# Adding a three-part mask with four full-height matmuls in place of two full-height and two half-height ones

### Which function is being tuned?

```python
q = (h @ Wq).reshape(bsz, q_len, NH, HD).transpose(0, 2, 1, 3)   # NH 16, HD 64
k = (kv @ Wk).reshape(bsz, k_len, NKV, HD).transpose(0, 2, 1, 3) # NKV 4
...
scores = jnp.einsum('bhqd,bhkd->bhqk', q, k) / math.sqrt(HD)
scores = scores + attention_mask          # (32, 1, 64, 64), float32
probs = jax.nn.softmax(scores.astype(jnp.float32), axis=-1).astype(q.dtype)
attn = jnp.einsum('bhqk,bhkd->bhqd', probs, v)
```

### What does the change do?

A sixth 128x128 matrix, E1, joins the constants (0/1, only rows 0 to 63 set), between E2 and the others, which move up by one. Each of the two banks now gets two matmuls over all 128 partitions, m3a with E2 and m3b with E1, the first bank's both ahead of the second's. Before, each bank got one matmul over 128 partitions (m3a), and then one over 64 partitions (m3b): rows 0 to 63 for the first bank, rows 64 to 127 for the second.

```diff
--- before.py
+++ after.py
@@ -46,8 +46,8 @@
 
 RV = {n: i for i, n in enumerate(["bo0", "bo1", "bo2", "b2", "g1", "be1", "g2", "be2", "g3", "be3", "g4", "be4"])}
 
-C_ID, C_E2, C_SA, C_SB, C_S2, C_ROPEQ, C_COS, C_SIN, C_END = 0, 128, 256, 384, 512, 640, 768, 832, 896
-NSEL = 5
+C_ID, C_E2, C_E1, C_SA, C_SB, C_S2, C_ROPEQ, C_COS, C_SIN, C_END = 0, 128, 256, 384, 512, 640, 768, 896, 960, 1024
+NSEL = 6
 NK3 = NKV * HD3
 
 RG = 4
@@ -66,6 +66,7 @@
     c[p, C_ID + p] = 1.0
     for col in range(128):
         c[p % S == col % S, C_E2 + col] = 1.0
+        c[(p < S) & (p % S == col % S), C_E1 + col] = 1.0
         c[p % 32 == col % S, C_SA + col] = 1.0
         c[p % 32 == col % S - 32, C_SB + col] = 1.0
         c[p % 32 == col // S, C_S2 + col] = 1.0
@@ -434,13 +435,13 @@
                 if ph == 1:
                     for s in range(2):
                         for r in range(RG):
-                            mm(ps[:, S_BANK[r], :], idb[rows[r], 2 + s, :],
+                            mm(ps[:, S_BANK[r], :], idb[rows[r], 3 + s, :],
                                bself[rows[r], s, :].unsqueeze(1).to_broadcast([32, NP, S]),
                                start=(s == 0), stop=False, skip_group_check=True)
                 elif ph == 2:
                     for r in range(RG):
                         two = slice(32 * r, 32 * r + 2)
-                        mm(ps[:, S_BANK[r], :], idb[two, 4, :],
+                        mm(ps[:, S_BANK[r], :], idb[two, 5, :],
                            bcross[two, TG * g:TG * g + TG, :].unsqueeze(2).to_broadcast([2, TG, 4, S]),
                            start=True, stop=False, skip_group_check=True)
                 for t in range(TG):
@@ -733,12 +734,10 @@
                 banks = [bank_of("s0", n), bank_of("s1", n)]
                 for j in range(2):
                     take_bank(f"s{j}", n)
-                    mm(banks[j], idb[:, 1, :], m3a[:, 2 * n:2 * n + 2, :].unsqueeze(1).to_broadcast([128, 4, 2, S]),
-                       start=True, stop=False, skip_group_check=True)
-                for j in range(2):
-                    rows = slice(j * S, j * S + S)
-                    mm(banks[j], idb[rows, 1, :], m3b[rows, 2 * n:2 * n + 2, :].unsqueeze(1).to_broadcast([S, 4, 2, S]),
-                       start=False, stop=False, skip_group_check=True)
+                    for e, m in enumerate((m3a, m3b)):
+                        mm(banks[j], idb[:, 1 + e, :],
+                           m[:, 2 * n:2 * n + 2, :].unsqueeze(1).to_broadcast([128, 4, 2, S]),
+                           start=(e == 0), stop=False, skip_group_check=True)
                 toks = [slice((2 * u + b) * S, (2 * u + b) * S + S) for b in range(2)]
                 for a in range(2):
                     if u == 0 and a == 0:
```

### What did one profiled run look like?

The page is one execution under the profiler, slowest core; times in us unless marked ns, Lnnn a source line. Parts: engine busy times, 40 slices in busy tenths (PEclk is TensorE's granted clock), DMA queues, the critical chain, the costliest instruction groups (busy, mean ns, idle before and its releaser), DMA issues.

```text
span 512.0 us, 17286 instructions
## 1 busy us (share of the span) xinstructions
PE 463.3 (91%) x7032; PEld 377.1 (74%) x7032; DVE 353.5 (69%) x893; ACT 306.5 (60%) x738; POOL 271.3 (53%) x331
## 2 busy tenths in 40 slices
PE   4899999999999999897767778999999999999885
PEld 4577778777787877786655567888888888878674
DVE  6778756577677777475767645869687786767542
ACT  1377777677777777757443636574656555555441
POOL 5475876679787788634343523545443445451210
PEclk9799999999999999999979988999999999999999
DMA  8950000000000000000000000000000000000000
GB/s 293 234 197 3 3 2 3 3 3 3 3 1 3 4 3 3 1 1 2 1 0 3 1 3 1 3 13 1 13 2 13 3 1 13 3 12 1 13 2 20
DMA packets 12277, 11.36 MB, mean 22 GB/s; under 512 B 5160, under 2 KB 10152, under 8 KB 12200
## 3 DMA queue, kind: packets, MB, share of 16 engines
q1 hardware_dynamic: 11624, 9.01, 6.4%
q10 hardware_dynamic: 576, 1.26, 0.7%
HBM read 9.22 MB, written 1.05 MB: 20 GB/s over the span
## 4 chain that ended last, share of the span: by engine, by line
PE 63%; issue 12%; DVE 9%; POOL 8%; ACT 6%; DMA 1%; POOLq 0%; DVEq 0%; ACTq 0%
PE ps L468 7%; PE ps L642 5%; PE ps L482 4%; PE ps L756 4%; PE ps L658 4%; PE ps L458 4%; PE ps L680 4%; PE ps L450 4%; PE ps L637 3%; PE ps L650 2%; PE ps L408 2%; PE ps L688 2%; PE ps L779 2%; PE ps L493 2%; PE ps L409 2%
## 5 line engine op out<-in xcount | busy, mean ns | idle before, releaser
L1256 DVE TENSOR_REDUCE negm<-ps 128x8 bf16<-128x512 f32 x96 | 59.6, 683 | 26.0 <-PE ps L450 26.0
L856 ACT ACTIVATE shared<-ps 128x512 f32<-128x512 f32 x96 | 57.2, 601 | 20.9 <-PE ps L468 19.1
L1643 POOL TENSOR_TENSOR rstd<-veps,neghalf 128x2 f32<-128x2 f32 x40 | 28.9, 723 | 74.1 <-DVE veps L1280 55.4
L1716 POOL TENSOR_TENSOR wide<-wide,cv 128x1024 f32<-128x1024 f32 x24 | 45.4, 1893 | 30.6 <-DVE wide L1235 30.6
L468 PE MATMUL ps<-cst,p 128*128 128x128 f32 x384 | 58.7, 276 | 0.4 <-ACT shared L856 0.4
L468 PEld LDWEIGHTS ps<-cst,p 128*128 128x128 f32 x384 | 45.2, 141 | 16.1 <-issue 9.5
L850 ACT ACTIVATE p<-ps 128x512 f32<-128x512 f32 x96 | 54.3, 596 | 4.1 <-PE ps L458 4.0
L1766 POOL TENSOR_TENSOR probs<-p,rc 128x512 f32<-128x512 f32 x32 | 33.0, 1044 | 35.1 <-DVE rc L1524 35.0
L1041 ACT ACTIVATE late<-ps 128x512 f32<-128x512 f32 x32 | 17.3, 592 | 34.1 <-PE ps L779 34.1
L658 PE MATMUL ps<-wo,late 128*128 128x128 f32 x256 | 32.7, 282 | 2.5 <-ACT late L1041 2.5
L658 PEld LDWEIGHTS ps<-wo,late 128*128 128x128 f32 x256 | 31.7, 197 | 4.1 <-issue 3.5
(11 more groups left out here) (199 smaller groups left out, 1193.2 us busy)
## 6 DMA issues: line engine op xcount, KB each, us to landing
late<-in_mask_l SPq DMA_DIRECT2D x2, 512.0 KB, 12.3
result<-x_all SPq DMA_DIRECT2D x8, 128.0 KB, 1.8
x_all<-in_x_tok SPq DMA_DIRECT2D x1, 768.0 KB, 7.4
wide<-in_ctx_t SPq DMA_DIRECT2D x1, 768.0 KB, 8.9
rv<-in_rv ACTq DMA_DIRECT2D x1, 768.0 KB, 8.1
wa<-in_wa SPq DMA_DIRECT2D x1, 512.0 KB, 10.8
w<-in_w SPq DMA_DIRECT2D x2, 256.0 KB, 7.8
wq<-in_wq SPq DMA_DIRECT2D x1, 512.0 KB, 7.5
```

Source lines behind the costliest of these rows:

```text
L856: A_(pt[:, w % 2, r, :], ring_of("p", w, r), ACT.Copy).then_inc(sm["act_pt"], 1)
L1256: V.tensor_reduce(negm[:, n % 4, :], ps[:, S_BANK[r], :].rearrange("p (a k) -> p a k", k=S), AX.X, ALU.max, negate=True).then_inc(sm["dve_ ...
L1716: P.tensor_tensor(r_op[:, w % 2, :, :], k_t[:, w % 2, :].unsqueeze(1).to_broadcast([128, 4, GT]), head_masks.unsqueeze(2).to_broadcast([12 ...
```

### How long did it take before?

| what | value |
|---|---|
| median of 3 runs | 513.77 us (511.58 to 514.31) |
| the profiled execution, its own time | 513.77 us |
| its span in the profile | 512.0 us |
| TensorE matmuls busy | 463.3 us, 91% |
| TensorE weight loads busy | 377.1 us, 74% |
| VectorE / ScalarE / GpSimd busy | 69% / 60% / 53% |
| chain that ended last: TensorE / issue / VectorE / GpSimd / ScalarE | 63% / 12% / 9% / 8% / 6% |
| mean granted TensorE clock | 0.976 |

### Did it help?

Slower: a run takes 0.64% more time than it did.

The changed kernel took 518.59 us in the median of 9 runs (515.58 to 518.98), the kernel before 513.92 us in as many (510.97 to 515.06). The ratio is 1.0064, with a 95% interval of 1.0039 to 1.0091: 3.3 us slower, between 2.0 and 4.7. The medians themselves lie 4.7 us apart, because the nine times of the changed kernel fall into two groups, four from 515.58 to 516.27 us and five from 518.59 to 518.98, and the median falls into the upper one. In another set, 12 runs against 35 of the kernel before, the same change gave 1.0053 (1.0029 to 1.0076), 2.7 us. Over all executions of which the span is on record, the mean time is 516.7 us for 46 of the changed kernel and 513.7 us for 55 of the one before, 3.0 us apart, of which 2.9 us lie in the span. Two executions of the kernel before, of 548.43 and 1156.90 us, are slow ones and are left out of every comparison here.

A forecast was written before the change was run, and what follows sets the result against it. TensorE was taken to bound the last layer; each block gains 0.22 us and saves 0.10 us, 2.0 us for 16, cut to 1.6 us for waits, giving 515.4 us, range 512.4 to 517.6.

The forecast's parts named there:

- The overlap of the pair: In each mask block, the two 64-row matmuls share 0.39 us and cost one; losing this adds 0.22 us.
- The change of tile: In each mask block, switching from 128 to 64 rows, or to 64x64 scores, adds about 0.10 us; one switch goes.
- The wait for the second bank: In each mask block, it moves behind two matmuls instead of one; the rows show no wait, so nothing is gained.
- The constants: In the first layer, off the path of the mask blocks, the wider constant and cast cost at most 0.2 us.
- Waits that swallow a part of the addition: After some mask blocks, waits absorb part of the added time, so 1.6 us is taken instead of 2.0 us.
- the sum of the blocks: Over 16 mask blocks, 0.12 or 0.13 us added in each, 2.0 us in all.

### Why was the prediction right in its direction and its mechanism, and too small in its sum?

**The main cause.** Before, the two half-height matmuls of a block, on different rows of the array and into different banks, ran side by side and together cost one pass of 512 columns. Four full-height matmuls cost four passes instead of three, 0.22 us more, and save one change of tile, 0.10 us. Between the same two points of the program, with the clock at its upper level throughout, the kernel with the old pairs takes 148.68 us, with full-height matmuls 149.91 us: 1.2 us for 11 blocks, 0.11 us each, and so 1.8 us for 16. Over the whole program the cleanest pair of executions, both at a mean granted clock of 0.977, is one with the new constants and the old pairs, 511.7 us, and one with the new constants and full-height matmuls, 513.6 us, where the first block starts within 0.02 us and the rest differs by 0.39, 1.24 and 0.25 us in the three stretches that follow: 1.9 us, of which the last stretch, with one block in it, has 0.1 us that no block explains. These 1.8 to 1.9 us are the part of the measured 3.3 us (2.0 to 4.7) which is shown; the rest is not.

**The forecast beside the measurement.** 515.4 us was forecast, 1.6 us over before, with a range of 512.4 to 517.6 us. The ratio puts the changed kernel at 517.2 us, inside that range near its upper end, and the median of its nine runs, 518.59 us, lies outside. A change of less than half a per cent was called likeliest, at 0.72; measured were 0.64% and, in a second set of runs, 0.53%, both with intervals that reach down below half a per cent.

**The overlap of the pair, forecast from equal starts: right.** With the two half-height matmuls moved apart, each behind the full-height one of its bank, the kernel took 519.39 us against 513.69 us, by the ratio 1.28% more, and their starts stood 0.31 to 0.32 us from their neighbours. With both left out it took 508.42 us, 1.0% less. The Trainium skill, TensorEngine Tiling (Array Packing), Key Properties, says that different tiles can load weights and multiply in parallel. The trace agrees: the pair shared 0.39 us.

**The change of tile, 0.10 us, one of two saved: right.** Among the four full-height matmuls the starts are 0.21 to 0.22 us apart, and 0.31 us at the one border left. With the half-height matmuls moved apart a block has four borders, and all of them showed it. The same section of the Trainium skill says that a change of the tiling mode makes the engine drain first. The trace fits: each border has 0.10 us beside it.

**The wait for the second bank, forecast as nothing: right.** Full-height matmuls with the first parts of both banks ahead of the second parts gave the same 0.86 us of chain per block and a ratio of 1.0066 (1.0037 to 1.0096).

**The constants, forecast at 0.2 us at most: right in the traces, missed in the timed runs.** At equal clock the new constants alone have a span of 511.9 us against 512.0 us. But in the timed runs they gave ratios of 1.0042 (1.0019 to 1.0064) and 1.0028 (1.0005 to 1.0051) by themselves, 2.2 and 1.4 us, both intervals above 0.2 us; a wider load alone, 128 unused columns, gave 1.0014, with an interval that reaches below 1. Added to the 1.8 us of the blocks that would be the 3.3 us measured. Against such a sum stands one comparison: full-height matmuls gave a ratio to the kernel before of 1.0054 with the old constants and of 1.0053 with the new ones. The two agree only within 1.3 us, so it rules out 2 us for the constants on top of the matmuls, and not 1 us.

**Waits that swallow a part of the addition: wrong in the main.** The sum of 2.0 us for the blocks was cut to 1.6 us. The first four blocks, where the engine also waits, gave 0.39 us in the pair of executions above and 0.32 us in another pair of equal clock (61.85 against 61.53 us), where four times 0.11 us is 0.45: about 0.1 us was taken up and not 0.4. Waits took up more in the other direction, when the third part was left out (0.25 us a block in place of 0.32).

**The step that failed: the sum of the blocks taken for the whole change, with the constants at 0.2 us and the clock equal on both sides.** The blocks alone come to 0.37%, inside the half per cent. Beyond the blocks the executions show 1.2 us more, 3.0 us on average against 1.8. Two things can move a whole execution by that much here, and the runs don't divide it between them. One is the constants, as said. The other is the clock. Two executions of the same changed kernel had spans of 511.4 and 515.2 us. Their difference of 3.8 us lies in two stretches, 2.25 us between the first and fifth mask block and 1.60 us behind the sixteenth, and in both the granted clock is what differs; in the last, sixteen matmuls took 3.64 us at a mean clock of 0.72 where they take 2.02 at 1.00. The Trainium skill, TensorE: Matmul & The Clock Gate, Part 1, says that the window by which the gate judges is free-running and isn't reset when a kernel starts, so that one kernel finds it at another point each time. The executions agree: from 5 to 20 us, the kernel with the new constants alone had a mean clock of 0.89 once and of 0.77 once.

For the clock speaks this. No execution of the kernel before, in the 55 that are compared, had a span over 514.1 us. Add the 1.9 us of the blocks and the changed kernel should end by 516.0 us; of its 46 executions 13 had spans of 516.5 us and more, with a mean clock of 0.973 where its 27 shortest (under 514.6 us) had 0.977. With the new constants alone, none of 22 was over 514.5 us. The mean clock over all executions was 0.975 for the changed kernel and 0.977 for the one before, by an estimate worth 0.9 us of work at full clock in 515 us (from 0.9751 and 0.9768); but the difference of the two means is uncertain by nearly as much as it is large. For the new constants alone it was 0.976, worth 0.2 us by the same estimate, where their spans are 1.3 us longer on average: there the clock doesn't explain it. So the cause of the missing 1.2 us stays open. None of the executions of 516.5 us and more has a trace, and nothing was tried that holds the clock up throughout.

### What carries over to other kernels?

In this kernel two matmuls on half of the rows, on different halves and into different banks, cost one pass as long as they stood side by side; apart, each cost a full pass and a change of tile on either side. Count passes and borders: here 3 passes and 2 borders against 4 passes and 1, 0.22 us for a pass of 512 columns and 0.10 us for a border. A difference below one per cent in a kernel whose TensorE clock falls in places can't be read from the span of one execution: cut both traces at the same instructions, and compare the stretches in which the granted clock is the same.

### What was not expected of the hardware?

Two executions of one kernel differ by 3.8 us of 511 with no instruction changed, in the stretches where the granted clock differs; the same waits of 0.83 and 1.29 us ended once in a clock of 1.00 and once in one of 0.72. And a kernel that differs only by constants, one of whose profiled executions is equal to that of before within 0.1 us, came out 0.42% and 0.28% over it in two sets of timed runs (intervals 1.0019 to 1.0064 and 1.0005 to 1.0051).
